# A three-layer feature-crossing tower in fp32: layer 0 in three rounded passes, and the scaling shared out anew

### What is the reference?

```python
e = stack([tbl_f[ids[:, f]] for f in range(39)], axis=1)       # (1024, 39, 16)

def _cin_forward(x, weights, biases):                          # B=1024, 39 fields, D=16, S=128
    x0, xk, outs = x, x, []
    for idx, s in enumerate((128, 128, 128)):
        w = weights[idx].reshape(39, xk.shape[1], s)
        out = einsum('bid,bjd,ijs->bsd', x0, xk, w) + biases[idx][None, :, None]
        outs.append(out)
        xk = out
    return sum(concatenate(outs[1:], axis=1), axis=-1)

h = concatenate([z, dense_ctx], axis=1)                        # (1024, 272)
h = maximum(h @ W_top1 + b_top1, 0)                            # 512
h = maximum(h @ W_top2 + b_top2, 0)                            # 256
y = h @ W_top3
```

### Which lines change?

From the third quad on, each product tile is split into a rounded part (`high`, ScalarE) and a remainder (`low`, VectorE, four buffers), and layer 0's fp32 matmul becomes three fp32r matmuls, as in layer 1. VectorE scales groups 3, 6 and 9 instead of 4 and 9; group 9's fourth field is added to the bias `b1`, which was a leaf of its own, so that 28 leaves are left for 32 and the first addition has four leaves for eight. VectorE's additions are issued in two parts, two ahead of group 6 and three behind it, and its products are spread anew. In the tail ScalarE copies the last quad's `g` ahead of its roundings for the top layers. `w0` and its transposed partner lie in `g`'s space until they are split.

```diff
-DVE_GROUPS = (4, 9)
-ACT_GROUPS = (0, 1, 2, 3, 5, 6, 7, 8)
+DVE_GROUPS = (3, 6, 9)
+ACT_GROUPS = (0, 1, 2, 4, 5, 7, 8)
...
-LEAVES = 32
+
+LEAVES = 28
 STEPS = 5
-ONTO = {4: 2, 9: 7}
+ONTO = {3: 0, 6: 5, 9: 8}
...
+ROUND_AT = {23: (2, 0), 26: (2, 1), 33: (2, 2), 36: (2, 3), 3: (1, 4), 6: (1, 5), 13: (1, 6)}
...
+                pool.wait_ge(act_scaled, (b + 1) * NA + ACT_GROUPS.index(4) + 1)
+                pool.wait_ge(dve_scaled, (b + 1) * ND + DVE_GROUPS.index(3) + 1)
                 pool.sem_inc(additions_begun, 1)
                 pool.dma_start(m[:, c % 2, 0:8, :], m[:, c % 2, 8:16, :], accum_op=ALU.add).then_inc(low_added[c], 16)
...
-                pool.wait_ge(act_scaled, b * NA + ACT_GROUPS.index(6) + 1 + RING)
+                pool.wait_ge(act_scaled, (b + 1) * NA + ACT_GROUPS.index(7) + 1)
+                pool.wait_ge(dve_scaled, (b + 1) * ND + DVE_GROUPS.index(6) + 1)
                 pool.sem_inc(additions_begun, 1)
-                pool.dma_start(m[:, c % 2, 16:20, :], m[:, c % 2, 20:24, :], accum_op=ALU.add).then_inc(mid_added[c], 16)
...
-                pe.wait_ge(pairs_ready, q * TILES + tile + 1)
-                pe.matmul(pv[:, :], w0[:, tile, :], pairs[0:ROWS, tile, :], start=(tile == 0),
-                          stop=(tile == TILES - 1)).then_inc(pairs_used, 1)
+                start, stop = tile == 0, tile == TILES - 1
+                if isinstance(q, int) and q < 2:
+                    pe.wait_ge(products_made, q * TILES + tile + 1)
+                    pe.matmul(pv[:, :], w0[:, tile, :], pairs[0:ROWS, tile, :], start=start, stop=stop).then_inc(pairs_used, 1)
+                    return
+                if isinstance(q, int) and q == 2 and tile == 0:
+                    pe.wait_ge(w0h_ready, 1)
+                    pe.wait_ge(w0l_ready, 1)
+                pe.wait_ge(high_made, (q - 2) * TILES + tile + 1)
+                pe.matmul(pv[:, :], w0h[:, tile, :], high[:, tile, :], start=start, stop=False)
+                pe.matmul(pv[:, :], w0l[:, tile, :], high[:, tile, :], start=False, stop=False)
+                pe.wait_ge(low_made, (q - 2) * TILES + tile + 1)
+                pe.matmul(pv[:, :], w0h[:, tile, :], low[:, tile % LOWS, :], start=False,
+                          stop=stop).then_inc(pairs_used, 1)
...
-                if n in DVE_GROUPS:
-                    pe.wait_ge(dve_scaled, b * ND + DVE_GROUPS.index(n) + 1)
+                occupant, since = (n - BANKS, b + 1) if n >= BANKS else (n + GROUPS - BANKS, b)
+                if occupant in DVE_GROUPS:
+                    pe.wait_ge(dve_scaled, since * ND + DVE_GROUPS.index(occupant) + 1)
                 else:
-                    pe.wait_ge(act_scaled, b * NA + ACT_GROUPS.index(n) + 1)
+                    pe.wait_ge(act_scaled, since * NA + ACT_GROUPS.index(occupant) + 1)
...
-            for half in range(2):
-                act.dma_start(m[:, half, LEAVES - 1, :], t["b1"].partition_broadcast(P)).then_inc(consts_in, 16)
+            act.dma_start(b1[:], t["b1"].partition_broadcast(P)).then_inc(consts_in, 16)
...
+            act.wait_ge(w0_ready, 1)
+            nc.scalar.activation(w0h[:], w0, ACT.Copy).then_inc(w0h_ready, 1)
...
+            def round_product(q, tile):
+
+                act.wait_ge(products_made, q * TILES + tile + 1)
+                nc.scalar.activation(high[:, tile, :], pairs[0:ROWS, tile, :], ACT.Copy).then_inc(high_made, 1)
...
+                    if at in ROUND_AT:
+                        ahead, tile = ROUND_AT[at]
+                        if ahead == 2 and far or ahead == 1 and not last and n > 0:
+                            round_product(q + ahead, tile)
...
+            for c in range(QBLOCKS):
+                keep_g(QUADS - 1, c, SEGQ - 1)
             act.wait_ge(mlp_in, 11 * 16)
             act.wait_ge(t_ready, QUADS * QBLOCKS * GROUPS)
             act.wait_ge(z_kept, SEGMENTS - 1)
             nc.scalar.activation(dense_r, dense.rearrange("p a n -> p (a n)"), ACT.Copy).then_inc(mlp_rounded, 1)
             nc.scalar.activation(wt1d_r, wt1d, ACT.Copy).then_inc(mlp_rounded, 1)
-            for c in range(QBLOCKS):
-                keep_g(QUADS - 1, c, SEGQ - 1)
...
+            dve.wait_ge(w0h_ready, 1)
+            nc.vector.tensor_tensor(w0l[:], w0, w0h[:].bitcast(F32), ALU.subtract).then_inc(w0l_ready, 1)
...
+            def low_part(q, tile):
+
+                dve.wait_ge(high_made, (q - 2) * TILES + tile + 1)
+                past, user = (q, tile - LOWS) if tile >= LOWS else (q - 1, tile + LOWS if tile + LOWS < TILES else tile)
+                dve.wait_ge(pairs_used, past * TILES + user + 1)
+                nc.vector.tensor_tensor(low[:, tile % LOWS, :], pairs[0:ROWS, tile, :],
+                                        high[:, tile, :].bitcast(F32), ALU.subtract).then_inc(low_made, 1)
...
-                for k, (i, onto) in enumerate(zip(FIELDS[n], FIELDS[ONTO[n]])):
-                    mm = m[:, c % 2, leaf(onto), :]
-                    ins = nc.vector.scalar_tensor_tensor(mm, pt[:, n % BANKS, k * S:(k + 1) * S], x[:, par, c, i:i + 1], mm,
-                                                         ALU.mult, ALU.add)
+                for k, i in enumerate(FIELDS[n]):
+                    mm = m[:, c % 2, leaf(ONTO[n], k), :]
+                    onto = mm if k < len(FIELDS[ONTO[n]]) else b1[:]
+                    ins = nc.vector.scalar_tensor_tensor(mm, pt[:, n % BANKS, k * S:(k + 1) * S], x[:, par, c, i:i + 1],
+                                                         onto, ALU.mult, ALU.add)
...
-                n, other = ((8, 24), (4, 4), (4, 16), (2, 2), (1, 1))[step]
+                n, other = ((4, 24), (4, 4), (4, 20), (2, 2), (1, 1))[step]
...
+                    if n == 0 and c == 0:
+                        product(q + 1, 1 - par, 2)
+                    if n == 0 and c == 1:
                         product(q + 1, 1 - par, 6)
-                    if c == 2:
-                        diagonal(q, par, n == 0)
-                    if c == 3 and ahead > 1:
-                        product(q + 2, par, 0)
-                    scale(q, par, c, 4)
+                    scale(q, par, c, 3)
+                    if n == 0 and c == 0:
+                        product(q + 1, 1 - par, 3)
                     if c == 3 and ahead > 0:
                         split_v(q + 1, 1 - par)
                     if c > 0 or n > 0:
-                        for step in range(STEPS):
+                        for step in range(2):
+                            add(*before, step)
+                    scale(q, par, c, 6)
+                    if c > 0 or n > 0:
+                        for step in range(2, STEPS):
                             add(*before, step, n == 0 or (n == 1 and c == 0))
-                    if c == 3 and ahead > 1:
+                    if c == 0 and n == 0:
+                        product(q + 1, 1 - par, 4)
+                    if c < 2 and ahead > 0 and n > 0:
+                        low_part(q + 1, 4 + 2 * c)
+                    if c == 0 and ahead > 0 and n > 0:
+                        product(q + 1, 1 - par, 6)
+                    if c == 1 and ahead > 1:
+                        product(q + 2, par, 0)
+                    if c > 1 and ahead > 1:
+                        low_part(q + 2, 2 * c - 4)
+                        product(q + 2, par, 2 * c - 2)
+                    scale(q, par, c, 9)
+                    if c == 0 and n == 0:
+                        product(q + 1, 1 - par, 5)
+                    if c == 0 and ahead > 0 and n > 0:
+                        low_part(q + 1, 5)
+                    if c == 1 and ahead > 1:
                         product(q + 2, par, 1)
-                    scale(q, par, c, 9)
-
-            dve.wait_ge(consts_in, 16 * 6)
+                    if c == 1:
+                        diagonal(q, par, n == 0)
+                    if c > 1 and ahead > 1:
+                        low_part(q + 2, 2 * c - 3)
+                        product(q + 2, par, 2 * c - 1)
```

More of the change, by code:

```diff
@@ L30 @@
 TILES = -(-DISTS // DT)
+LOWS = 4
 ROWS = DT * F
@@ L41 @@
 FIELDS = [range(4 * n, 4 * n + 4) for n in range(8)] + [range(32, 35), range(35, 39)]
-DVE_GROUPS = (4, 9)
-ACT_GROUPS = (0, 1, 2, 3, 5, 6, 7, 8)
+DVE_GROUPS = (3, 6, 9)
+ACT_GROUPS = (0, 1, 2, 4, 5, 7, 8)
 BANKS = 5
-RING = BANKS - 1
 NA, ND = len(ACT_GROUPS), len(DVE_GROUPS)
 SLOTS = QBLOCKS * GROUPS
-LEAVES = 32
+LEAVES = 28
 STEPS = 5
-ONTO = {4: 2, 9: 7}
+ONTO = {3: 0, 6: 5, 9: 8}
 STORED = 16 * PARTS
@@ L60, with leaf @@
 TURN_X_AT = 5
+ROUND_AT = {23: (2, 0), 26: (2, 1), 33: (2, 2), 36: (2, 3), 3: (1, 4), 6: (1, 5), 13: (1, 6)}
 LAYER2_AT = {20 + n: range(2 * n, min(2 * n + 2, F)) for n in range(20)}
-def leaf(i):
-    return i if i < 16 else i - 4
+def leaf(n, k):
+    return 4 * ACT_GROUPS.index(n) + k
 def bass_dlrm_cin_tower(nc, t):
@@ L89, in bass_dlrm_cin_tower @@
         pairs = sb("pairs", [P, TILES, QPOINTS])
-        w0 = sb("w0", [ROWS, TILES, S])
-        w0t = sb("w0t", [ROWS, TILES, S])
```

(99 more changed lines are left out.)

### What does the profiler show before the change?

How to read it: one execution, slowest core, us unless ns; L and a number is a source line. 1 busy time by engine, 2 the same in 40 slices (tenths; PEclk the granted TensorE clock), 3 DMA queues, 4 the chain that set the end, 5 groups by cost and what they waited for, 6 DMA issues and landing times.

```text
span 1320.8 us, 23691 instructions
## 1 busy us (share of the span) xinstructions
PE 1265.5 (96%) x5080; PEld 936.9 (71%) x5080; DVE 913.6 (69%) x1964; ACT 1150.5 (87%) x4193; POOL 662.1 (50%) x643
## 2 busy tenths in 40 slices
PE   1799999999999999999999999999999999999878
PEld 0477777777787777777787777777777777777554
DVE  2388777778647778778746778778746777776720
ACT  1599999999969999999959999999968999999912
POOL 7765555565525556555535655556534556411200
PEclk9899999999999999999999999999999999999979
DMA  6686677676637676676645676676655677665500
GB/s 180 179 188 142 146 157 156 145 154 145 150 69 160 146 157 142 148 159 144 149 98 127 146 157 148 145 157 142 143 118 118 146 152 149 142 136 112 99 23 0
DMA packets 97211, 180.76 MB, mean 137 GB/s; under 512 B 17019, under 2 KB 30096, under 8 KB 97148
## 3 DMA queue, kind: packets, MB, share of 16 engines
q0 software_dynamic: 48128, 103.38, 45.4%
q1 hardware_dynamic: 46632, 73.10, 16.9%
q10 hardware_dynamic: 2388, 3.60, 0.9%
HBM read 74.20 MB, written 5.12 MB: 60 GB/s over the span
## 4 chain that ended last, share of the span: by engine, by line
PE 90%; ACT 3%; DVE 2%; DMA 1%; POOL 1%; issue 1%; SPq 0%; POOLq 0%; DVEq 0%; ACTq 0%
PE pt L375 21%; PE pt L377 21%; PE pt L376 21%; PE pv L359 14%; PE px L396 5%; PE pg L385 5%; ACT m L521 2%; DVE m L667 1%; PE px L351 1%; PE pt L472 1%; DMA m<-m 1%; POOL looked L286 1%; DVE m L645 0%; DMA pairs<-wt_dram 0%; PE pt L409 0%
## 5 line engine op out<-in xcount | busy, mean ns | idle before, releaser
L521 ACT ACTIVATE m<-pt,x 128x128 f32<-128x128 f32 x3968 | 1080.5, 432 | 82.5 <-PE pt L377 59.4
L375 PE MATMUL pt<-w1h,vh 128*128 128x512 f32 (+1 forms) x1280 | 629.8, 492 | 2.7 <-DVE vl L634 1.8
L377 PE MATMUL pt<-w1h,vl 128*128 128x512 f32 (+1 forms) x1280 | 499.5, 390 | 0.0
L376 PE MATMUL pt<-w1l,vh 128*128 128x512 f32 (+1 forms) x1280 | 499.0, 390 | 0.0
L645 DVE SCALAR_TENSOR_TENSOR m<-pt,x,m 128x128 f32<-128x128 f32 x1024 | 288.0, 344 | 287.5 <-PE pt L377 259.2
L286 POOL DMA_INDIRECT looked<-tables_dram,idx_now x330 | 383.0, 1161 | 124.8 <-issue 109.0
L667 DVE TENSOR_TENSOR m<-m 128x512 f32<-128x512 f32 (+2 forms) x512 | 389.7, 761 | 16.7 <-DMA m<-m 3.6
L305 POOL DMA_DIRECT2D m<-m x128 | 124.2, 970 | 407.2 <-DVE m L645 313.0
L375 PEld LDWEIGHTS pt<-w1h,vh 128*128 128x128 f32 x1280 | 241.1, 188 | 109.5 <-issue 52.4
L376 PEld LDWEIGHTS pt<-w1l,vh 128*128 128x128 f32 x1280 | 242.1, 189 | 97.3 <-issue 50.3
L377 PEld LDWEIGHTS pt<-w1h,vl 128*128 128x128 f32 x1280 | 241.0, 188 | 51.9
(11 more groups left out here) (51 smaller groups left out, 225.7 us busy)
## 6 DMA issues: line engine op xcount, KB each, us to landing
m<-m POOLq DMA_DIRECT2D x128, 512.0 KB, 5.2
pairs<-xt_dram SPq DMA_DIRECT2D x224, 234.0 KB
m<-m POOLq DMA_DIRECT2D x128, 256.0 KB, 4.9
fields<-xt_dram SPq DMA_DIRECT2D x32, 234.0 KB
looked<-tables_dram,idx_now POOLq DMA_INDIRECT x330, 4.1
xt_dram<-looked SPq DMA_DIRECT2D x64, 53.6 KB
xrow<-xt_dram SPq DMA_DIRECT2D x32, 78.0 KB
xt_dram<-looked SPq DMA_DIRECT2D x32, 48.8 KB
```

The costliest lines, as they stand in the source:

```text
L375: pe.matmul(out, vh[:, par, pts], w1h[:, cols], start=True, stop=False)
L376: pe.matmul(out, vh[:, par, pts], w1l[:, cols], start=False, stop=False)
L377: pe.matmul(out, vl[:, par, pts], w1h[:, cols], start=False, stop=True).then_inc(t_ready, 1)
L521: ins = nc.scalar.activation(m[:, c % 2, leaf(i), :], pt[:, n % BANKS, k * S:(k + 1) * S], ACT.Copy, scale=x[:, par, c, i:i + 1])
```

### What were the times without the change?

| what | figure |
|---|---|
| busy, share of the span | TensorE 96%, ScalarE 87%, VectorE 69%, GpSimd 50% |
| chain of waits, by engine | TensorE 90%, ScalarE 3%, VectorE 2% |
| chain, by line | L375, L376, L377 21% each, L359 14%, L396 5%, L385 5% |
| L521 ScalarE scaling, 128x128 | 3,968 times, 1080.5 us busy |
| L645 VectorE scaling, 128x128 | 1,024 times, 288.0 us busy |
| L667 VectorE additions | 128x1024: 128 times, mean 1214 ns; 128x512: 256 times, mean 702 ns |
| L628 VectorE products, 117x512 | 224 times, 145.3 us busy |
| L584 ScalarE rounding to fp32r, 128x512 | 4 times, mean 621 ns |

### Faster or slower?

Slower: a run takes 1.0% more time than it did.

The changed kernel takes 1338.12 us (median of 4 runs, 1337.58 to 1339.1) for 1324.18 us before: 1.0105 times as long, 95% interval 1.0088 to 1.0123. It became 14 us slower.

A forecast was written before the change was run, and what follows sets the result against it. TensorE was taken to set the pace around layer 0, with no room on ScalarE. Savings of 12 us, 3 us and about 10 us, less 1 us at the start, gave 1324 - 24 = 1300 us; predicted 1299, range 1285 to 1315.

The forecast's parts named there:

- Three fp32r passes cost TensorE 0.70 us for 0.86: Layer-0 tile on TensorE: three fp32r passes take 0.70 us for the fp32 matmul's 0.86; seven tiles save 1.1 us per quad.
- ScalarE's load stays: ScalarE per quad: 16 scalings fewer at 0.27 us, seven roundings more at 0.6, no net change, 35.1 us.
- VectorE's work grows by 6.5 us and makes it the fullest engine: VectorE per quad: more groups and subtractions, halved additions, plus 6.5 us to 35.3; from idle engine to fullest.
- VectorE's lag behind TensorE stays under 2 us, which five banks can hold; a quad takes about 35.6 us: Within a quad: VectorE trails TensorE by under two microseconds, which five banks hold, so a quad takes about 35.6 us.
- The later quads save 12 us, and 3 more where layer 2 runs: Some 27 quads save about 0.45 us each (12 us); three quads with layer 2 save 1.1 us each (3 us).
- The tail saves 10 us: Tail: layer 2 starts at 1267.98 us, its operands are ready some 10 us earlier, so about 10 us goes.
- The start may lose 1 us: Start of the kernel: a possible loss of 1 us.
- The way to the other side: quads of 37 us, 1338 us in all: Quads: three engines at about 35 us stall each other, 37 us a quad, about 1338 us; chance of slower 0.09.

### Why the forecast of 1299 us was wrong

The main cause of the slower time is VectorE, which now hands PSUM banks back too late. It got the remainders of layer 0 and a third group to scale, its busy time per quad rose from 28.1 to 33.7 us, and TensorE, which had hardly waited for it, waits: the weight load that opens a group stood 74.7 us for VectorE's scalings, for 0.9 before. With layer 0 put back to one fp32 matmul, and all else as changed, a quad took 36.05 us again (as before the change) for 36.9; with layer 0's subtractions alone left out, 35.8 us, and the kernel 1310.3 us for 1338.1; with ScalarE's roundings left out instead, it took 1338.9.

Point by point:

- *Three fp32r passes cost TensorE 0.70 us for 0.86.* Right. Layer 0's first pass and the pass behind its third start at 793.38 and 794.08 us, 0.70 apart. TensorE's own work fell by some 1.1 us a quad; the quad grew by 0.9, so it waits about 2 us in each (in two quads the opening loads stood 2.0 and 2.9 us for VectorE).
- *ScalarE's load stays.* Right within 1 us: 34.3 us per quad for 35.1. A rounding takes 0.52 us (from 773.14 to the next start at 773.66), for my 0.6.
- *VectorE's work grows by 6.5 us and makes it the fullest engine.* The first is about right, 5.6 us by the busy times of a quad. The second isn't: ScalarE is still busier. What one operation costs was not the error: a subtraction of 512 columns takes 0.683 us, as a product did. (The Trainium skill, VectorE: DVE Perf Modes, in its section on TRN2's errata, gives 0.691 us for an fp32 addition of 512 columns; the traces, with 0.702 before and 0.684 after, agree within 2%.)
- *VectorE's lag behind TensorE stays under 2 us, which five banks can hold; a quad takes about 35.6 us.* This is the step that failed. At 789.44 us VectorE began a group that had been made at about 785.7, 3.7 us earlier; in between it had scaled one group and done three additions, a subtraction and a product. With the scaling itself, 1.1 us, the bank came back after 4.8 us. TensorE could have used it after about 4.4 (an estimate: its passes there come 0.4 us later than in a block without a wait), and its next pass in that bank started 0.05 us after the scaling's end. I had added up work per quad and set it against the quad; what counts is how long the other work between two scalings may be. With the additions in one part ahead of group 6, the same work took 1349.7 us.
- *The later quads save 12 us, and 3 more where layer 2 runs.* Together they lost 17.4 us: the 24 without layer 2 lost 19.8, and the stretches with it saved 2.4, nearly as forecast. Of the miss of 39 us (1338 for 1299) the 17.4 lost and the 15 not saved are 32.
- *The tail saves 10 us.* Right: 9.3 us from the last remainder of `v` to the end. ScalarE's last scalings end at 1276.0 us and layer 2 starts at 1283.3, 7.3 us later, for 15.9 before (1252.1 and 1268.0).
- *The start may lose 1 us.* It lost 7.5. The changed order puts the third quad's first product into the first quad's second block, where its operands had not landed; it stood 5.46 us in front of a scaling. TensorE's next pass stood 5.35 us for that scaling, and after it TensorE's granted clock was 0.50 (1.2 GHz) for 4.4 us, which costs an estimated 2 us more. With that product and the next moved to the following block, the time up to the second quad was 2.2 us shorter: two shorter waits, 1.62 us for VectorE and 2.41 us for ScalarE, came in place of the long one.
- *The way to the other side: quads of 37 us, 1338 us in all.* That total came, to the microsecond, but by luck: I had named three full engines that stall each other, and none was full; taking 91 us of busy time from ScalarE changed nothing. The sum behind it was another one too, 27 us lost in the quads and none at the start, for 19.8 and 7.5.

The Trainium skill, Perfetto Trace Analysis, section "Identifying the Most-Contended Engine", calls the engine with the highest occupancy the one to optimize first, and judges TensorE by the busy share of its weight loads and by the arithmetic it gets done instead. Here the occupancies point at ScalarE (84% of the span, VectorE 81%, TensorE's weight loads 72%), and the run without roundings shows that this misleads here: 91 us less for ScalarE (84% to 77% of the span), no gain. The Trainium skill, Perfetto Trace Analysis, section "Optimization Strategy", says that a gap which repeats on the engine that should be full can mean too few buffers; the gaps in front of a group's first pass look like that, but no run here had more than five banks, so it isn't tested.

Two explanations that I held for a time fell. One was uneven load within a quad: leaving out three subtractions where VectorE waits for TensorE gave 18.5 us, leaving out three where TensorE waits for it gave 15. The other was the loop through the two halves of `m`, in which ScalarE waits for `y`: a tree that ends earlier made the kernel slower by 11.5 us. Without subtractions a quad still stays 1 us above TensorE's own work; in its trace the two waits for a bank in a quad, 0.44 and 0.71 us, both follow ScalarE's scaling of one group, which no run tested. Why every second quad takes 0.8 us longer than the one before it is open: it has one wait for VectorE more (four, 2.9 us, for three, 2.0), and the difference goes away with the subtractions (35.9 and 35.7 us).

### What carries over to other kernels?

When two engines empty a ring of banks, forecast the release, not the load: for each scaling, add up what stands in front of it in its engine's order since the bank was filled, and compare that with the time until TensorE wants the bank again. An engine at 92% of a quad may stop TensorE for 2 us while one at 94% stops it for 0.4. Before a large operand is split to make TensorE faster, count what the split costs the engine that hands back the banks; here 0.16 us off a TensorE tile cost 0.6 us of VectorE.

### What did the runs show of the hardware that I had not expected?

The response to VectorE's work is far from one to one and flattens: of a quad's 36.9 us, leaving out three subtractions (1.8 us) takes 0.65 to 0.75 us off, and leaving out the other four (2.4 us) only about 0.4 more. ScalarE's 91 us less of busy time came back as 92 us more of waiting. And one wait can cost more than its length: after TensorE had stood 5.35 us in the first quad, its granted clock was 0.50 (1.2 GHz) for 4.4 us of work, an estimated 2 us on top.
